# Scores of an attention as twelve 32-row products in four row tiles and four banks

**Trace summary.** One profiled execution on the slowest core, in us unless ns is written; L12 is line 12 of the kernel. 1 busy time (PEld: TensorE's weight loads), 2 busy tenths in 40 slices (PEclk: granted clock), 3 DMA queues, 4 the chain that ended last, 5 costly groups with the idle time before them and its releaser, 6 DMA issues.

```text
span 394.6 us, 7052 instructions; the slowest of 8 cores (392.6 to 394.6 us)
## 1 busy us (share of the span) xinstructions
PE 372.7 (94%) x2208; PEld 297.9 (76%) x2208; DVE 276.1 (70%) x1084; ACT 235.8 (60%) x749; POOL 178.2 (45%) x251
## 2 busy tenths in 40 slices
PE   2899999999999999999999999999998799999985
PEld 1667858665778899898998998988896486767654
DVE  6839475769877887786676767777632956686794
ACT  3458886988743464546564434645456488578781
POOL 5230536386752556553563432666211145425452
PEclk9999999999999999999999999999999899999999
DMA  7931038021000033040050030030010000000011
GB/s 204 200 113 57 0 69 122 33 61 63 2 0 0 2 84 78 0 122 0 2 151 11 1 120 2 2 101 2 0 60 2 1 1 2 0 22 22 20 42 61
DMA packets 13076, 18.08 MB, mean 46 GB/s; under 512 B 880, under 2 KB 13040, under 8 KB 13040
## 3 DMA queue, kind: packets, MB, share of 16 engines
q1 hardware_dynamic: 12896, 17.44, 17.3%
q10 hardware_dynamic: 144, 0.20, 0.1%
HBM read 16.06 MB, written 1.57 MB: 45 GB/s over the span
## 4 chain that ended last, share of the span: by engine, by line
PE 82%; ACT 5%; DMA 5%; DVE 2%; issue 2%; POOL 1%; SPq 0%; POOLq 0%; DVEq 0%
PE bank L312 17%; PE bank L314 16%; PE bank L313 16%; PE bank L420 9%; DMA weights<-weight 5%; PE bank L564 5%; PE bank L445 4%; PE bank L579 4%; PE bank L577 4%; PE bank L459 3%; ACT kT L688 2%; PE bank L555 2%; ACT probs L697 2%; ACT probsT L706 1%; PE bank L372 1%
## 5 line engine op out<-in xcount | busy, mean ns | idle before, releaser
L312 PE MATMUL bank<-weights_high,odd_high 128*128 128x384 f32 x240 | 91.9, 383 | 0.0
L697 ACT ACTIVATE probs<-probs,neg_row_max 128x128 f32<-128x128 f32 x192 | 75.0, 397 | 12.3 <-DVE row_abs L1069 12.0
L313 PE MATMUL bank<-weights_low,odd_high 128*128 128x384 f32 x240 | 80.5, 335 | 0.0
L920 POOL TENSOR_TENSOR probs<-probs,inv_kept 128x512 f32<-128x512 f32 x44 | 45.6, 1063 | 77.2 <-DVE inv_kept L1077 77.2
L314 PE MATMUL bank<-weights_high,odd_high 128*128 128x384 f32 x216 | 72.6, 336 | 0.0
L420 PE MATMUL bank<-kT,qT 128*128 128x512 f32 x96 | 51.1, 625 | 3.3 <-DVE neg_row_max L1059 3.3
L312 PEld LDWEIGHTS bank<-weights_high,odd_high 128*128 128x128 f32 x240 | 45.2, 189 | 4.8 <-issue 1.8
L1059 DVE CUSTOM_DVE_ANT_0 probs<-adj,bank 128x128 f32<-128x128 f32 x192 | 43.2, 282 | 8.0 <-PE bank L420 7.8
L313 PEld LDWEIGHTS bank<-weights_low,odd_high 128*128 128x128 f32 x240 | 45.3, 189 | 3.0
L314 PEld LDWEIGHTS bank<-weights_high,odd_high 128*128 128x128 f32 x216 | 40.6, 188 | 0.0
L1180 DVE TENSOR_TENSOR qT<-bank,vectors 128x384 f32<-128x384 f32 x48 | 26.6, 555 | 17.7 <-PE bank L314 17.6
(11 more groups left out here) (109 smaller groups left out, 852.9 us busy)
## 6 DMA issues: line engine op xcount, KB each, us to landing
weights<-weight SPq DMA_DIRECT2D x17, 576.0 KB, 4.9
vectors<-vector SPq DMA_DIRECT2D x19, 192.0 KB, 7.3
x<-x_in SPq DMA_DIRECT2D x8, 192.0 KB, 6.9
y_out<-x SPq DMA_DIRECT2D x8, 192.0 KB, 1.9
adj<-adj_in SPq DMA_DIRECT2D x2, 256.0 KB, 10.1
consts<-consts_in ACTq DMA_DIRECT2D x1, 192.0 KB, 3.5
```

Of the source, the lines that this page charges most:

```text
L312: pe.matmul(to, left_high, right_high, start=c == 0, stop=False)
L313: pe.matmul(to, left_high, right_low, start=False, stop=False)
L697: ins = act.activation(probs[:, a % 2, h], probs[:, a % 2, h], ACT.Exp, scale=-1.0, bias=neg_row_max[:, a % 2, h:h + 1], accum_out=row_sum ...
L920: pool.tensor_tensor(probs[:, a % 2, at], probs[:, a % 2, at], inv_kept[:, a % 2, at].unsqueeze(2).to_broadcast([128, PER_CHUNK, NODES]), ...
```

**Timings so far.**

| what | value |
|---|---|
| median of three runs | 398.37 us (395.98 to 398.55) |
| profiled execution | 396.39 us |
| its span on the slowest core | 394.6 us |
| TensorE busy | 372.7 us, 94% |
| VectorE busy | 276.1 us, 70% |
| ScalarE busy | 235.8 us, 60% |
| GpSimd busy | 178.2 us, 45% |

**Task.**

```python
q = (h @ Wq.T).reshape(b, n, 12, 32)
k = (h @ Wk.T).reshape(b, n, 12, 32)
v = (h @ Wv.T + bv).reshape(b, n, 12, 32)
scores = jnp.einsum('bqhd,bkhd->bhqk', q, k) * scale + bias   # bias from adj
p = softmax(scores)                                           # rows that are all zero give 0
out = jnp.einsum('bhqk,bkhd->bqhd', p, v).reshape(b, n, 384)
return out @ Wo.T + bo
```

**Patch.** The scores of a graph are made at once, as twelve products of 32 rows by 128 columns. Head g of each chunk uses row tile g and bank g, so four banks hold all scores of a graph, and their first product waits for all queries and keys of the group and for the whole graph before to be read. Keys are kept in the form of the queries, without zeros: one copy of 128 partitions per chunk in place of four of 32, and no zeroing of a buffer. VectorE alone copies the keys of the first, second and fourth group of four graphs, ScalarE alone those of the third. Projections, the third chunk of transposed h and transposed probabilities share two banks by a table of uses. The order in the steps changes accordingly: scores of a + 2 stand whole behind the first transposed chunk, and key projections of the next group are spread over two steps.

```diff
@@ -88,8 +88,7 @@
                    odd_high[:, :].rearrange("p (c b n) -> p c b n", c=CHUNKS, b=GROUP))
         hT_low = (sb("hT_low", [128, CHUNKS, GROUP, NODES], F32R), sb("odd_low", [128, CHUNKS, GROUP, NODES], F32R))
         qT = sb("qT", [128, 2, CHUNKS, GROUP, NODES])
-        kT = sb("kT", [128, CHUNKS, GROUP, PER_CHUNK, NODES])
-        kT_halves = kT[:, :].rearrange("p c b g n -> p (c b g n)").rearrange("p (h n) -> p h n", h=2)
+        kT = sb("kT", [128, 2, CHUNKS, GROUP, NODES])
         values = sb("values", [128, VALUES, FEATURES])
         probs = sb("probs", [128, 2, HEADS, NODES])
         probsT = sb("probsT", [128, CHUNKS, PER_CHUNK, NODES])
@@ -124,13 +123,12 @@
 
 
         bank = [ctx.enter_context(nc.psum_tensor(f"bank{i}", [128, 512], F32)) for i in range(8)]
-        proj_bank, score_bank, probsT_bank, headsT_bank, y_bank = bank[0:2], bank[2:4], bank[4:6], bank[6], bank[7]
+        score_bank, pair_bank, headsT_bank, y_bank = bank[0:4], bank[4:6], bank[6], bank[7]
         left_bank, right_bank, gT_bank, u_bank, own_bank, mix_bank = bank[0:6]
         u_at, attnT_at = u_bank[:, 0:NODES], u_bank[:, NODES:2 * NODES]
 
 
-        consts_loaded, half_set, keys_zeroed, keys_zeroed_dve = (
-            sem(s) for s in ("consts_loaded", "half_set", "keys_zeroed", "keys_zeroed_dve"))
+        consts_loaded, half_set = (sem(s) for s in ("consts_loaded", "half_set"))
         x_loaded = [sem(f"x_loaded{b}") for b in range(GRAPHS)]
         adj_loaded = [sem(f"adj_loaded{half}") for half in range(2)]
         vectors_loaded = [sem(f"vectors_loaded{p}") for p in range(PASSES)]
@@ -200,13 +198,41 @@
                 return u - 1
             return None
 
+
+
+        def uses_of_pair(late):
+            first = [] if late else ([("h", 0, 2)] + [("q", 0, m) for m in range(CHUNKS)]
+                                     + [("k", 0, m) for m in range(CHUNKS)])
+            begin = ([("v", 0, 0), ("v", 1, 0), ("v", 2, 0), ("h", 1, 2), ("v", 3, 0)]
+                     + [("q", 1, m) for m in range(CHUNKS)])
+            steps = []
+            for t in range(GRAPHS):
+                steps += [("t", t, m) for m in range(CHUNKS)]
+                if t + 4 < GRAPHS:
+                    steps.append(("v", t + 4, 0))
+                steps += [("k", 1, m) for m in {0: (0,), 1: (1, 2)}.get(t, ())]
+            return first + begin + steps
+
+        PAIR_USES = (uses_of_pair(False), uses_of_pair(True))
+
+        BESIDE_USES = [(kind, 0, m) for kind in ("h", "q", "k") for m in range(CHUNKS)]
+
+        def bank_of(late, kind, index, chunk):
+            use = (kind, index, chunk)
+            if late and use in BESIDE_USES:
+                if kind == "h":
+                    return (headsT_bank, y_bank)[chunk % 2]
+                return (headsT_bank, y_bank)[BESIDE_USES.index(use) % 2]
+            return pair_bank[PAIR_USES[late].index(use) % 2]
+
         def hT_bank(n, c):
 
-            if n == 0:
-                return (headsT_bank, y_bank, proj_bank[0])[c]
-            if n == 2:
-                return (headsT_bank, y_bank)[c % 2]
-            return (headsT_bank, y_bank, probsT_bank[0])[c]
+            if n != 2 and c < 2:
+                return (headsT_bank, y_bank)[c]
+            return bank_of(n // 2, "h", n % 2, c)
+
+        def probsT_bank(a, m):
+            return bank_of(a // GRAPHS, "t", a % GRAPHS, m)
 
         def mixed_at(c):
 
@@ -338,19 +360,26 @@
                     pe.wait_ge(q_kept, CHUNKS * n + chunk + 1)
                 elif kind == "k":
                     wait_k(n, chunk)
+                elif kind == "t":
+                    wait_probsT(GRAPHS * late + index, chunk)
                 else:
                     pe.wait_ge(v_kept, GRAPHS * late + index + 1)
 
-            def projection_bank(late, kind, index, chunk):
-
-                j = ORDER.index((kind, index, chunk))
-                beside = late and j < 9
-                if late and j in (9, 10):
-
-                    pe.wait_ge((left_kept, right_kept)[j % 2], CONVS)
-                elif late or j > 3:
-                    wait_read(late, ORDER[j - 2])
-                return ((headsT_bank, y_bank) if beside else proj_bank)[j % 2]
+            def wait_free(late, kind, index, chunk):
+
+                use = (kind, index, chunk)
+                if late and use in BESIDE_USES:
+                    wait_read(late, BESIDE_USES[BESIDE_USES.index(use) - 2])
+                    return
+                j = PAIR_USES[late].index(use)
+                if j > 1:
+                    wait_read(late, PAIR_USES[late][j - 2])
+                elif late and j == 0:
+
+                    pe.wait_ge(own_kept, CONVS)
+                elif late:
+
+                    wait_conv_done(pe, CONVS - 1)
 
             def transpose_h(n, c):
                 if n == 2 and c < 2:
@@ -386,13 +414,16 @@
                 mm.then_inc(made, 1)
 
             def project_q(n, m):
-                project_chunk(n, 0, m, projection_bank(n // 2, "q", n % 2, m), q_made)
+                wait_free(n // 2, "q", n % 2, m)
+                project_chunk(n, 0, m, bank_of(n // 2, "q", n % 2, m), q_made)
 
             def project_k(n, m):
-                project_chunk(n, 1, m, projection_bank(n // 2, "k", n % 2, m), k_made)
+                wait_free(n // 2, "k", n % 2, m)
+                project_chunk(n, 1, m, bank_of(n // 2, "k", n % 2, m), k_made)
 
             def project_v(a):
-                to = projection_bank(a // GRAPHS, "v", a % GRAPHS, 0)
+                wait_free(a // GRAPHS, "v", a % GRAPHS, 0)
+                to = bank_of(a // GRAPHS, "v", a % GRAPHS, 0)
                 i = FIRST_MATRIX[pass_of_attention(a)] + 2
                 wait_weight(i)
                 b = a % GROUP
@@ -402,23 +433,25 @@
                                  weights_high[:, slot(i), c], weights_low[:, slot(i), c], c)
                 mm.then_inc(v_made, 1)
 
-            def scores(a, m):
-                t, n = CHUNKS * a + m, a // GROUP
+            def scores(a):
+
+                n = a // GROUP
                 if a % GROUP == 0:
 
-                    pe.wait_ge(q_kept, CHUNKS * n + m + 1)
-                    wait_k(n, m)
-                if a == GRAPHS and m == 0:
-
-                    pe.wait_ge(gT_rounded, CONVS)
-                elif a == GRAPHS and m == 1:
-
-                    pe.wait_ge(attnT_kept, CONVS)
-                elif t >= 2:
-
-                    pe.wait_ge(scores_kept, t - 1)
-                pe.matmul(score_bank[t % 2][:, :], qT[:, n % 2, m, a % GROUP], kT[:, m, a % GROUP], start=True,
-                          stop=True).then_inc(scores_made, 1)
+                    pe.wait_ge(q_kept, CHUNKS * n + CHUNKS)
+                    wait_k(n, CHUNKS - 1)
+                if a == GRAPHS:
+                    for kept in (left_kept, right_kept, gT_rounded, attnT_kept):
+                        pe.wait_ge(kept, CONVS)
+                elif a > 0:
+                    pe.wait_ge(scores_kept, CHUNKS * a)
+                for m in range(CHUNKS):
+                    for g in range(PER_CHUNK):
+                        at = slice(g * HEAD, (g + 1) * HEAD)
+                        mm = pe.matmul(score_bank[g][:, m * NODES:(m + 1) * NODES], qT[at, n % 2, m, a % GROUP],
+                                       kT[at, n % 2, m, a % GROUP], start=True, stop=True,
+                                       tile_position=(g * HEAD, 0))
+                mm.then_inc(scores_made, 1)
 
             def wait_probsT(a, m):
                 late, t = divmod(a, GRAPHS)
@@ -478,14 +505,10 @@
             def start_attention(a0):
 
                 n = a0 // GROUP + 1
-                scores(a0, 0)
-                scores(a0, 1)
+                scores(a0)
                 project_v(a0)
-                scores(a0, 2)
-                scores(a0 + 1, 0)
                 project_v(a0 + 1)
-                scores(a0 + 1, 1)
-                scores(a0 + 1, 2)
+                scores(a0 + 1)
                 project_v(a0 + 2)
                 for c in range(CHUNKS):
                     transpose_h(n, c)
@@ -494,37 +517,36 @@
                     project_q(n, m)
 
             def attention_step(a):
-                t = a % GRAPHS
-                ahead = t + 2 < GRAPHS
+                t, n = a % GRAPHS, a // GROUP + 1
+                if t + 2 < GRAPHS:
+                    transpose_probs(a, 0)
+                    scores(a + 2)
+                    transpose_probs(a, 1)
+                    transpose_probs(a, 2)
+                    if t + 4 < GRAPHS:
+                        project_v(a + 4)
+                    if t == 1:
+                        project_k(n, 1)
+                    if t > 0:
+                        project_out(a - 1)
+                    weigh_values(a, 0)
+                    weigh_values(a, 1)
+                    weigh_values(a, 2)
+                    if t < 2:
+                        project_k(n, 2 * t)
+                    return
```

(140 more changed lines are left out.)

1 line of the change is left out of this document (removed).

**Effect.** The edit saved 3.4% of the run time.

The changed kernel takes 384.1 us (median of four runs) beside 397.75 us for the kernel before; the ratio is 0.966, with a 95% interval of 0.961 to 0.971. One of the four runs, at 401.1 us, fell in a slower state of the chip; it is in the median and left out of the ratio, and the other three took 383.5 to 384.6 us. In a second session the same kernel took 383.69 us against 397.21 us, ratio 0.967 (0.964 to 0.969). The profiled span went from 394.6 to 381.4 us.

A forecast was written before the change was run, and what follows sets the result against it. TensorE was taken to set the pace, ScalarE next; of about 28 us freed, some 9 us per attention (18 to 19 us together) would return, less 2 to 3 us for new waits: 382 us, range 374 to 393 us.

The forecast's parts named there:

- The size of TensorE's saving: Scores in both attentions: row tiles cost what column tiles do, 3.1 to 1.3 us a graph, about 28 us for 16.
- The rival: Score weight loads don't run side by side: 24 take 2.6 us, kernel at about 402 us; chance of slower 0.07.
- How much of it comes back in the steps: Attention steps: ScalarE is next; steps with four value projections left give about 1 us each, the last ones half.
- The stretch before the first step: Start of each attention, before its first step: ScalarE has slack, so about 3.5 us is saved.
- New waits that take back 2 to 3 us: Scores wait for all queries, keys and the graph before; projections and transposed probabilities share two banks: 2 to 3 us lost.
- Key copies on engines that mostly aren't last: Most 32-partition key copies and the zeroing go, from engines that mostly aren't last there; no separate size given.

**Why the prediction came out right, and which steps of it missed.**

**The main cause.** The kernel went from 397.75 to 384.1 us because twelve score products of a graph in four row tiles, whose neighbours run side by side, hold TensorE for 0.89 us a graph, where the three products before held it for 2.9 us, and TensorE set the pace of the attentions: it was busy for 61.8 of the 63.3 us of the first attention's steps. With the same twelve products ordered so that the three of one row tile follow each other, a graph's scores took 1.85 us and the kernel 391.8 us, 8.1 us slower. Each row tile has its own bank, so that run shows what the order is worth, and doesn't separate the change of row tile from the change of bank. Even so ordered the kernel is 5.4 us faster than the one before; how that splits among the still shorter scores, the single key copies and the new order of work wasn't measured. The Trainium skill, page "TensorE: Matmul & The Clock Gate", section "The mechanism", says that weight loads for another row group overlap with running products. The trace agrees: 24 loads of 128 columns fit into 0.76 us in rotating tiles and took 1.73 us tile after tile.

**The size of TensorE's saving: right in sum, in part by luck.** The forecast took a row tile to cost what a column tile costs and a graph's scores to fall by 1.8 us, from 3.1 to 1.3 us, 28 us for 16 graphs. TensorE's busy time fell by 27.7 us. Both terms were too long: a graph's scores held TensorE for 2.9 us before and 0.89 us after. The forecast had tripled 1.02 us of one product, where the three of a graph mostly took 0.87, 0.96 and 1.06 us, and counted a group of four tile products by its record of 0.43 us, not by the 0.36 us until the next work started. The rival, that the weight loads come one after another 0.11 us apart and the kernel ends at 402 us, is refuted by the 24 loads in 0.76 us.

**How much of it comes back in the steps: right in size, its reason mostly wrong.** About 5.5 us was forecast for the steps of each attention; 4.9 and 6.0 us came. That the size fits although the reason mostly doesn't is luck. The reason given was that ScalarE is next, busy for 8.75 of 9.12 us. That was read from one step that also rounds a weight. Over all eight steps before the change ScalarE was busy for 50.2 of 63.3 us, 79%. With the sums of the exponentials left out ScalarE had 16.3 us less work and the kernel took 381.25 us, only 2.4 us less (3.2 us against the kernel before of the same session). A part of the rest is an order: with a chunk of transposed probabilities copied ahead of four exponentials instead of after them, no work removed, the kernel took 381.5 us, 2.2 us less. The value projections share two banks with those transposes since the change, and had waited for that copy for 6.5 us in all. TensorE also waits for VectorE's low halves of the heads (2.8 us) and for GpSimd's normalised probabilities (2.5 us); which of these would bind next wasn't tried.

**The stretch before the first step: mis-sized.** 3.5 us was forecast for each attention. It was 3.8 us in the last and none in the first (19.0 and 19.3 us). TensorE had 2.6 us less work in the first and became idle for 2.9 us; in the last it had 3.0 us less, and its idle time, 3.3 us before the change, fell to 2.5 us. The step that failed is the remark that ScalarE has slack there, as if no other engine mattered. VectorE's chain of biases, maxima, values and splits has to run through before the next queries can be projected; in the chain of work that ended last VectorE's share went from 2% to 13%. With the third value projection moved ahead of the second graph's scores, to fill TensorE's waits, that chain took as long as ever (13.0 us from the first scores to the end of the last wait), TensorE's waits became one pause of 2.8 us, and the kernel took 386.8 us, 3.1 us more. Behind that pause in the first attention the granted clock was 0.50 for about three microseconds, which made that start 1.6 us longer.

**New waits that take back 2 to 3 us: right in kind, too small.** The forecast named the whole graph, the whole group of keys, and the shared pair of banks. In the first attention's start TensorE waits 1.0 us for a whole graph to be read, 1.3 us for values and 0.9 us just before for keys, and that start got no shorter. In the last it waits 1.8 us for the whole graph, where the kernel before had waited 3.3 us for VectorE at the same place, so nothing is lost there against it. The shared pair of banks adds 6.5 us of waits in the steps, of which one change of ScalarE's order brought back 2.2 us. An earlier release of the scores by chunk would have TensorE write a bank that VectorE still reads, and wasn't tried.

**Key copies on engines that mostly aren't last: wrong for the kernel as changed.** With every chunk's keys copied in four pieces of 32 partitions again, the kernel took 391.9 us, about 8 us more. A copy of 32 partitions takes 577 ns on ScalarE and one of 128 takes 587 ns, and scores now wait for all keys of a group, so the copies lie on the path. VectorE was also busy for 6.2 us more and ScalarE for 15.9 us more. In the kernel before, the small copies had held TensorE for 0.8 us. The 8.1 us of the order of products and the 8 us of the copies are therefore not shares of a sum: the short scores bring the time, and the single copy keeps the new coarse wait from taking it back.

**What to carry to other kernels.**

Products of 32 rows pay when consecutive ones change the row tile, and here the bank with it: the order of two loops was worth 8 us, with the same instructions. When a change releases work in larger pieces, look at the copies that stand in front of the piece, as they move onto the path even if they were hidden before. Read the engine that will bind next from all the steps of a stage, not from the fullest one, and look at the chain between engines as well as at their load. Work moved into an engine's waits buys nothing while another engine's chain sets the end of the stretch.

**What the runs showed of the hardware that was not expected.**

- Weight loads of 128 columns, two for each product, start about 25 ns apart when each product goes to another row tile than the one before ((0.76 - 0.19) / 23, a load taking 0.19 us), and about 67 ns apart when three products in a row share a tile ((1.73 - 0.19) / 23).
- A row-tile product of 128 columns next to others costs 74 ns of TensorE with its two passes (0.89 / 12), and 154 ns tile after tile (1.85 / 12).
- A copy of 512 columns out of a bank took 577 ns with 32 partitions and 587 ns with 128 on ScalarE, and 692 ns with either on VectorE.
- With the third value projection moved ahead, a pause of TensorE of 2.76 us in the first attention was followed by 0.7 us at the full clock and then by a granted clock of 0.50, 1.2 GHz, for about three (from 43.4 to 46.7 us). A pause of 2.69 us in the last attention of the same execution was followed by the full clock (granted 1.00 from 314.3 to 320.6 us), and in the changed kernel one of 1.8 us there was followed by 0.50 from 305.3 to 308.3 us. So the length of the pause alone doesn't tell. The start of the last attention has a granted clock of 0.93 before and 0.92 after the change, so the clock is hardly a part of that difference.
